# Second pair's scores and exponents ahead of the first pair's gates, and the last pair's products over both batches

## The edit

The second pair's scores are written to the banks of the gates (`tailP`) while the first pair's attention runs, and their minima and exponents follow there. The queries for them are made by VectorE, by batch, from the bias in PSUM (before: by GpSimd, from a copy in SBUF), and x and f of the second pair are loaded by batch. The first pair's gates wait for the last of the second pair's exponents. The last pair's near products and adds are made over both batches. The output product of the last pair, its squares, scale, finish and store go by halves of a batch, and epsilon comes in as one more column of the squares. All engines' orders are arranged anew; TensorE starts with 13 spins.

```diff
+            def next_queries(b):
+                dve.wait_ge(c_next_ps, 1)
+                dve.wait_ge(xT_in[NB + b], 16)
+                dve.tensor_tensor(xTs[1][:, b], tailP[:, 0, of(b)].unsqueeze(1).to_broadcast([P, CT, S]), xTs[1][:, b],
+                                  ALU.subtract).then_inc(q_next, 1)
...
                 def scores(b):
-                        pe.wait_ge(q_pool, 1)
-                        pe.wait_ge(kT_in[NB], 16)
-                        pe.wait_ge(x2_dv, 2 * b + 2)
+                        pe.wait_ge(q_next, b + 1)
+                        pe.wait_ge(kT_in[NB + b], 16)
+                    dst = attP[:, b] if s < 0 else tailP[:, 1 - b]
...
                 def first_gates(b):
                     if b == 0:
                         pe.wait_ge(w_low[0], 1)
-                        pe.wait_ge(c_bias, 1)
+                        pe.wait_ge(prob_sb, PAIRS * NB * ST)
...
                 def exps(b):
+                    src = attP[:, b] if s < 0 else tailP[:, 1 - b]
                     for t in range(ST):
-                        act.activation(prob[:, b, t, :], attP[:, b, t * S:(t + 1) * S], ACT.Exp,
+                        act.activation(prob[:, b, t, :], src[:, t * S:(t + 1) * S], ACT.Exp,
...
                 def sum_far_rows(b):
-                    need(dve, near_pool, NADD * (1 if s == PAIRS - 1 else b + 2))
+                    need(dve, near_pool, NADD * s)
...
+                def output_half(b, t):
+                    need(pe, sg_dv, (s - 1) * 2 + b + 1)
+                    pe.wait_ge(eps_dv, b + 1)
+                    at = slice(b * S + t * P, b * S + (t + 1) * P)
+                    for k in range(CT):
+                        ins = pe.matmul(half(b, t), soma[:, pa, k, at], WoF[:, k, :], start=(k == 0), stop=(k == CT - 1))
+                    ins.then_inc(o_ps, 1)
...
+                def finish_half(b, t):
+                    q = b * ST + t
+                    dve.scalar_tensor_tensor(
+                        out=y[:, pa, b, t, :], in0=y[:, pa, b, t, :], scalar=rstd[:, s - 1, q:q + 1],
+                        in1=x2b[:, pa, b, t, :], op0=ALU.mult, op1=ALU.add).then_inc(y_dv, 1)
...
             first.attend(0)
             first.attend(1)
...
             first.turn_x2(0)
-
-            spin(tailP[:, 1])
             first.turn_x2(1)
-            second.scores(0)
+            second.scores(1)
+
+            spin()
+            spin()
             first.first_hidden(0)
+            second.turn_prob(0)
             first.first_hidden(1)
             first.first_gates(0)
...
-            last.near_rows(0, 0)
-            last.near_rows(0, 1)
+            second.gate_sums(1)
+            last.near_unit(0)
+            last.near_unit(1)
             second.far_rows(0)
-            last.near_rows(0, 2)
-            last.near_rows(0, 3)
+            last.near_unit(2)
+            last.near_unit(3)
```

More of the change, by code:

```diff
@@ L164, in build @@
         negHalf = sb("negHalf", [P, NB * ST])
+        squares = sb("squares", [P, NB * ST, D + 1])
         rstd = sb("rstd", [P, PAIRS, NB * ST])
@@ L257, in build, with half @@
         scaled_dv, y_dv = sem("scaled_dv"), sem("y_dv")
+        eps_dv = sem("eps_dv")
+        def half(b, t, n=0):
+            return (nearP[t] if b == 0 else attP[:, t])[:, 0:D + n]
         def need(eng, s, value):
@@ L514, in _ @@
             keys_low(0)
-            gate_weights()
[L516 to L522, removed]
+            keys_low(1)
+            near_powers(12)
+            hidden_weights_low()
+            mods_weights()
+            first.residual_beta()
+            gate_weights_low(0)
+            soma_weights_low()
+            gate_weights_low(1)
+            gate_weights()
+            next_keys_low()
             near_powers(14)
-            next_keys_low()
-            soma_weights_low()
-            first.residual_beta()
+            near_low(12)
+            near_low(14)
             first.leaving(0)
-            near_low(12)
+            first.leaving(1)
+            second.add(3)
             both_weights_low()
-            second.add(3)
-            near_low(14)
-            first.leaving(1)
             second.add(4)
@@ L540, in _ @@
             second.add(11)
+            second.leaving(0)
             second.add(12)
@@ L544, in _ @@
             second.add(15)
[L545 to L552, removed]
             second.leaving(1)
[L554 to L557, removed]
             second.residual_beta()
[L559 to L563, removed]
-            last.inverse_root(0)
[L565 to L574, removed]
+            last.add(3)
+            last.add(4)
+            last.add(5)
+            last.add(6)
+            last.add(7)
+            last.add(8)
+            last.add(9)
+            last.add(10)
+            last.add(11)
+            last.add(12)
+            last.add(13)
+            last.add(14)
+            last.add(15)
+            last.inverse_root(0)
             last.inverse_root(1)
-            final.inverse_root(0)
-            final.inverse_root(1)
+            final.inverse_root_half(0)
+            final.inverse_root_half(1)
+            final.inverse_root_half(2)
+            final.inverse_root_half(3)
         @block.scalar
@@ L752, in squares_rows, with squares_half @@
                         q = b * ST + t
-                        act.activation((prob if s == PAIRS - 1 else kn)[:, b, t, :], tail[:, b, t * D:(t + 1) * D], ACT.Square,
+                        act.activation(prob[:, b, t, :], tail[:, b, t * D:(t + 1) * D], ACT.Square,
                                        scale=D ** -0.5, accum_out=var[:, s - 1, q:q + 1]).then_inc(sq_act, 1)
+                def squares_half(b, t):
+                    q = b * ST + t
+                    need(act, o_ps, NB + q + 1)
+                    act.activation(squares[:, q, :], half(b, t, 1), ACT.Square, scale=D ** -0.5,
+                                   accum_out=var[:, s - 1, q:q + 1]).then_inc(sq_act, 1)
                 def context_high(b):
@@ L878, in _ @@
             near_high(3)
+            keys_high(0)
+            first.exps(0)
             near_high(4)
-            keep_leave()
-            soma_weights_high()
+            near_high(5)
+            near_high(6)
+            first.prob_high(0)
+            first.exps(1)
+            keys_high(1)
+            keep_leave()
+            first.prob_high(1)
+            near_high(7)
+            near_high(8)
+            second.exps(0)
+            near_high(9)
+            hidden_weights_high()
             gate_weights_high()
-            near_high(5)
+            near_high(10)
             first.x2_high(0)
             first.x2_high(1)
-            near_high(6)
+            soma_weights_high()
             first.x2_whole(0)
+            near_high(11)
             first.x2_whole(1)
-            next_keys_high()
+            second.exps(1)
             first.context_high(0)
             first.first_hidden_gelu()
-            near_high(7)
+            first.context_high(1)
             first.first_hidden_high()
[L894 to L897, removed]
+            next_keys_high()
+            second.prob_high(0)
             first.first_mods_tanh(0)
@@ L901, in _ @@
             first.first_mods_high(1)
-            near_high(11)
             first.gate_tanh(0)
@@ L905, in _ @@
             first.first_keep_mods(0)
-            second.exps(0)
-            second.exps(1)
+            first.first_keep_mods(1)
+            both_weights_high()
             near_high(12)
-            second.prob_high(0)
-            first.first_keep_mods(1)
-            first.first_turned_mods(0)
+            near_high(13)
             second.prob_high(1)
-            second.soma_gelu(0)
-            near_high(13)
             near_high(14)
-            both_weights_high()
             near_high(15)
             second.x2_high(0)
+            first.first_turned_mods(0)
             second.x2_whole(0)
+            far_rows()
             first.first_turned_mods(1)
-            second.soma_gelu(1)
+            second.soma_gelu(0)
             second.keep_gated(0)
@@ L924, in _ @@
             second.x2_high(1)
+            second.context_high(0)
             second.x2_whole(1)
-            second.context_high(0)
+            second.soma_gelu(1)
+            second.context_high(1)
             second.hidden_gelu()
-            second.context_high(1)
             second.hidden_high()
             second.context_put(0)
+            second.mods_tanh()
+            second.mods_high()
+            second.keep_mods()
             second.context_put(1)
-            second.mods_tanh()
-            second.keep_mods()
+            second.keep_turned_mods()
             second.gate_tanh(0)
-            second.mods_high()
             second.gate_tanh(1)
-            second.keep_turned_mods()
             centred_output()
+            last.soma_gelu(0)
+            last.tanh_rows(0)
             last.keep_gated(0)
-            last.tanh_rows(0)
```

(218 more changed lines are left out.)

336 lines of the change are left out of this document (133 added, 203 removed).

## The program it belongs to

```python
# L0: attention with a bias per batch on the queries (S = D = 256)
q = x + braak_embed[stage][:, None, :]
x = x + softmax(q @ f.T) @ f
# L1: gated, modulated and decayed sums over positions
ctx = causal_ema(x, tau_ctx)
wg = sigmoid(concat([x, ctx]) @ Wg.T + bg);  gated = x * wg
mod = 0.5 + sigmoid(gelu(x @ Wn1.T + bn1) @ Wn2.T + bn2)      # 64 traces
traces = [causal_ema(gated * mod[..., d], tau[d]) for d in range(64)]
temporal = sum(traces[d] * softmax(blend, axis=0)[d])
gate = sigmoid(temporal @ Wtemp.T + btemp)
soma = gelu(x @ Wsoma.T + bsoma)
out = (soma * gate) @ Wout.T
x = x + (out - mean(out)) / sqrt(var(out) + 1e-5) * gamma + beta
```

## Baseline

| what | value |
|---|---|
| time, median of 3 runs | 108.64 us (108.51 to 111.25) |
| the profiled execution | 108.94 us, span of its slowest core 107.2 us |
| TensorE busy, whole span | 94.1 us (88%) |
| VectorE / ScalarE / GpSimd busy, whole span | 76.6 / 56.3 / 65.2 us |
| 37 to 66 us: TensorE / VectorE busy | 27.87 / 28.29 of 29 us |
| 66 to 80 us: TensorE / VectorE busy | 14.00 / 9.66 of 14 us |
| 80 to 96 us: TensorE / VectorE busy | 15.31 / 11.16 of 16 us |
| TensorE's granted clock | 0.99 to 1.00 in every stretch |

### One profiled run, no edit

The page is one execution under the profiler, slowest core; times in us unless marked ns, Lnnn a source line. Parts: engine busy times, 40 slices in busy tenths (PEclk is TensorE's granted clock), DMA queues, the critical chain, the costliest instruction groups (busy, mean ns, idle before and its releaser), DMA issues.

```text
span 107.2 us, 1783 instructions; the slowest of 8 cores (105.6 to 107.2 us)
## 1 busy us (share of the span) xinstructions
PE 94.1 (88%) x553; PEld 78.7 (73%) x553; DVE 76.6 (71%) x166; ACT 56.3 (53%) x146; POOL 65.2 (61%) x81
## 2 busy tenths in 40 slices
PE   0559999999998999998899999999999999969900
PEld 0145787879988567887588999989888889948600
DVE  0056222877989999999999999963579895434780
ACT  4108946999999957996252965015200307033330
POOL 6000099609998003299989888688987498770330
PEclk9999999999999999999999999999999999999999
DMA  2879999980000000000000000000000000002132
GB/s 55 194 190 317 294 261 361 301 248 34 0 3 0 0 0 0 6 0 0 0 0 0 0 3 0 6 0 0 0 0 9 0 0 0 0 0 98 54 141 98
DMA packets 3056, 7.16 MB, mean 67 GB/s; under 512 B 354, under 2 KB 488, under 8 KB 3048
## 3 DMA queue, kind: packets, MB, share of 16 engines
q1 hardware_dynamic: 3048, 7.06, 21.8%
HBM read 6.01 MB, written 1.05 MB: 66 GB/s over the span
## 4 chain that ended last, share of the span: by engine, by line
PE 45%; DVE 19%; ACT 10%; POOL 9%; issue 8%; DMA 4%; POOLq 1%; SPq 1%; DVEq 1%; ACTq 0%
POOL acc L469 8%; PE attP L1066 5%; PE nearP L1049 4%; DMA stI<-in_stage 4%; PE tailP L1118 3%; PE attP L1108 3%; PE recP L1144 3%; PE nearP L1035 3%; PE tailP L1283 3%; DVE near L1520 3%; ACT near L632 2%; DVE prod L1549 2%; PE tailP L974 2%; PE nearP L960 2%; PE tailP L1108 2%
## 5 line engine op out<-in xcount | busy, mean ns | idle before, releaser
L469 POOL TENSOR_TENSOR acc<-acc,prod 128x416 f32<-128x416 f32 (+12 forms) x26 | 16.7, 642 | 6.2 <-POOL acc L469 3.4
L1569 DVE TENSOR_TENSOR prod<-nearP,gT 128x480 f32<-128x480 f32 (+14 forms) x30 | 12.0, 420 | 5.8 <-PE nearP L1049 4.3
L459 POOL TENSOR_TENSOR acc<-acc,prod 128x832 f32<-128x832 f32 (+12 forms) x13 | 14.6, 1124 | 1.9 <-POOL acc L459 1.5
L1049 PE MATMUL nearP<-ms,near 128*128 128x128 f32 (+4 forms) x64 | 11.9, 303 | 0.0
L1549 DVE TENSOR_TENSOR prod<-nearP,gT 128x448 f32<-128x448 f32 (+11 forms) x22 | 10.6, 515 | 0.4 <-PE nearP L1035 0.2
L1049 PEld LDWEIGHTS nearP<-ms,near 128*128 128x128 f32 x64 | 9.4, 190 | 1.2 <-DVE prod L1569 0.3
L492 POOL TENSOR_TENSOR lv<-mN,leave 128x512 f32<-128x512 f32 x4 | 5.4, 1358 | 7.4 <-ACT mN L806 7.4
L438 POOL TENSOR_TENSOR knl<-kn,knh 128x512 fp32r<-128x512 f32 x2 | 2.5, 1262 | 11.2 <-ACT knh L673 11.2
L1035 PE MATMUL nearP<-ms,near 128*128 128x256 f32 (+4 forms) x32 | 8.6, 356 | 0.2
L974 PE MATMUL tailP<-still 128*128 128x512 bf16 x17 | 5.9, 451 | 3.0 <-DVE still L1464 3.0
L1144 PE MATMUL recP<-gn,lv 128*128 128x256 f32 x32 | 8.0, 381 | 0.0
(11 more groups left out here) (217 smaller groups left out, 293.2 us busy)
## 6 DMA issues: line engine op xcount, KB each, us to landing
out<-y SPq DMA_DIRECT2D x4, 256.0 KB, 2.0
prod<-in_weights SPq DMA_DIRECT2D x1, 640.0 KB, 8.3
xT<-in_x_chn SPq DMA_DIRECT2D x2, 256.0 KB, 3.7
kT<-in_f_chn SPq DMA_DIRECT2D x2, 256.0 KB, 5.9
kn<-in_f_pos SPq DMA_DIRECT2D x2, 256.0 KB, 6.5
gT<-in_x_chn SPq DMA_DIRECT2D x1, 512.0 KB, 9.4
xn<-in_x_pos SPq DMA_DIRECT2D x2, 256.0 KB, 11.0
y<-in_f_chn SPq DMA_DIRECT2D x1, 512.0 KB, 11.6
```

The lines of the kernel that those rows point to most:

```text
L459: pool.tensor_tensor(d, d, src, ALU.add).then_inc(near_pool, 1)
L469: pool.tensor_tensor(d, d, src, ALU.add).then_inc(near_pool, 1)
L1049: ins = pe.matmul(p[:, t * n:(t + 1) * n], near[:, j, t * P:(t + 1) * P], ms[:, pr, of(b)].rearrange("p (c k) -> p c k", k=CH)[:, :, 0:k], ...
L1569: dve.tensor_tensor(dst, src, gv, ALU.mult).then_inc(near_dv, 1)
```

## Expected

After a front with ScalarE and VectorE nearly full, TensorE was the limit nearly to 95 us, VectorE beside it up to 66. Terms 0.7 - 3.3 - 1.0 - 0.9 - 1.0 = -5.5 us, about 5 kept: 103.5 us, range 101.0 to 106.5.

## Measured

Change in run time: -5.7%.

The changed kernel takes 102.86 us (median; 101.66 to 102.92) where the kernel before took 108.95 us beside it: a ratio of 0.943, 95% interval 0.933 to 0.952. The profiled execution is the quickest of its four, 101.66 us, with a span of 99.8 us on its slowest core.

What follows compares the result with a forecast made beforehand.

Steps and rivals of the forecast that it cites:

- The front: Up to the first near product: the second pair's added work was to start the products 0.7 us later.
- the added work: Front: 1.9 us of exponents on ScalarE, some 3.5 us on VectorE, most fitting in gaps ahead of 20 us.
- The first pair: Stage behind the front: probabilities turned partly in the front, in place of spins, about -1.0 us.
- the turned probabilities: TensorE: turning probabilities partly in the front instead of spins was to save about 1.0 us.
- The last pair: Last pair's products and adds: wide matmuls -3.3 us on TensorE, and the temporal product's 0.89 us wait gone.
- the saving on the products: Last pair on TensorE: 32 wide matmuls (8.6 us) in place of 64 narrow ones (11.9 us), -3.3 us.
- The end: Behind the last add: 256 columns instead of 512, half the finish and squares, no epsilon add, -1.0 us.
- both temporal products behind the last add: End: both batches' temporal products wait for the last add, at no cost if TensorE is busy until then.
- the wait of 0.89 us: Last temporal product's wait: to go, as GpSimd's 13 wide adds (14.6 us) should end ahead of TensorE.
- The saving at the very end: Final steps on 256 columns instead of 512, with half the finish and squares and no epsilon add: -1.0 us.

## Afterwards

### Why the prediction was right about the time, and where its steps missed

**The time.** 103.5 us was forecast, with 101.0 to 106.5 us as the range, and 102.86 us was measured. Faster was right, and the size nearly so. The main cause of the gain is two parts of the change, of the same size within their intervals of over 1 us. One is the last pair's products over both batches: alone in the old kernel they gave 107.08 us for 109.27 us, and with them put back to one batch at a time 3.6 us of the gain went. The other is the second pair's scores and exponents, taken out of the stretch where VectorE and TensorE are full: with them put back, and the orders that go with them, the kernel took 105.81 and 106.76 us, by the ratio 3.5 us more, of which 2.3 us lie between the first near product and the last add, on every core. Four stages are told apart here: the front, up to VectorE's first near product; the first pair, up to the last pair's first product; the last pair, up to GpSimd's last add into `acc`; and the end. As medians over the cores, the front gave 2.0 us, the first pair 1.8 us and the last pair 4.5 us, and the end cost 0.9 us.

**The front: wrong in its sign.** The prediction added 5.4 us of work for ScalarE and VectorE, let most of it fit into early gaps, and put the first product 0.7 us later. Most of it did fit: VectorE's busy time ahead of 20 us rose from 6.40 to 11.43 us. But the first product came 2.0 us earlier (34.6 against 36.6 us). The step that failed is that it priced the added work and not the new start: the first scores began at 8.50 us instead of 11.18 us. The work was priced too high as well: up to the first product VectorE was busy for 24.4 us, 2.5 us more than before and not 3.5 (one of the two minima had stood there already), and ScalarE for 28.0 us, no more than before (28.1). TensorE's 12 spins, matmuls on zeros at the start, had a part in the earlier start but none in the time: with 3 of them the first product came 1.1 us later at the median, and the kernel took 102.41 us. How the rest of the 2.0 us divides among the new orders and loads was not tried. On the slowest core the added work does stand in the way: a query of the second pair waited for a load that landed at 13.37 us, and the first pair's second minimum, whose scores had ended at 12.73 us, began behind it at 14.07 us.

**The first pair: right in kind, too small.** Only the turned probabilities were counted, 1.0 us of TensorE, and only a part of them was thought to leave. The stage lost 1.8 us, and it grew by 2.4 us with the attention put back. Some of this is the shift of one multiplication by the gate (0.68 us of VectorE) across the stage's end, so the two pairs' stages together say more: 57.9 us before, 57.0 us with the attention moved and the last pair by batch, 53.9 us with the attention back and the last pair wide, and 51.6 us with both. So the move is worth 1.0 us beside the old last pair and 2.3 us beside the wide one (1.9 us against the old kernel with the wide pair alone, 53.6 us). The term that was mis-sized is this 1.0 us: all of the turned probabilities left the stage, TensorE had 1.6 us less to do in the two stages than with the attention put back, and VectorE's minimum, inverses and low part (1.6 us in the first pair's stage, where it is busy for 24.15 of 25.11 us) were left out, though the prediction had priced them for the front. Which of the two engines makes the time was not tried.

The move has a second effect that the prediction did not see: the exponents now run ahead of the first function that needs ScalarE's other table, so there are two table loads of 1283 ns where there were four. The Trainium skill ("ScalarE: Activation LUTs", What ACT_TABLE_LOAD costs) states about 1283 ns for the load, and these traces agree. It also states a drain that brings a switch to about 2.66 us. In the kernel before, ScalarE's rows around one switch are these:

```profile
35.57 0.41 ACT L801 COPY thM<-recP 128x256 f32<-128x256 f32 x1
35.99 1.28 ACT L694 ACT_TABLE_LOAD   x1
37.29 0.48 ACT L694 ACTIVATE prob<-attP,negmax 128x256 f32<-128x256 f32 x1
```

The copy ended at 35.98 us and the exponent began at 37.29 us, so this switch cost 1.31 us, and the measurement decides. What the two loads are worth in the kernel's time was not tried.

**The last pair: right size, other terms.** TensorE limits this stage, as was said: it was busy for 30.91 of 31.02 us and is for 26.55 of 26.55 us. The stage lost 4.5 us; 3.3 + 0.9 us had been forecast. But the saving on the products is 2.9 us (11.9 us of TensorE before, 9.0 us after), not 3.3, because the first pair's 8.6 us was taken for the last pair's. Most of the rest is the first batch's temporal product (1.9 us of TensorE), which left the stage: it had run beside the second batch's last adds, and now has to wait for them.

**The end: wrong that the temporal product moves for nothing.** The prediction said that both temporal products behind the last add cost nothing if TensorE is busy until then. TensorE was busy until then, and the end still grew by 1.8 us when the wide pair was put into the old kernel alone (13.5 against 11.7 us). Work carried from one side of an event to the other is not saved. Nor did the wait of 0.89 us go; it is 0.66 us, since GpSimd's adds do not end ahead of TensorE. They run back to back from 70.99 to 87.29 us with 0.17 us between them, and the last far products end at about the same time. The saving at the very end, 1.0 us by working on halves, was right: with whole batches put back the end took 13.5 us, with halves 12.6 us.

**Why the sum still came out.** The front (-2.0 for +0.7) and the first pair (-1.8 for -1.0) were better than forecast by 3.5 us, the end (+0.9 for -1.0) was worse by 1.9 us, and the last pair came out close (-4.5 for -4.2). That errors of opposite sign left the total so near is in part luck. The medians of the stages sum to 7.4 us, but the time fell by 6.1 us: the profiled execution was the quickest of four, and in the other three the slowest core had a span of about 101 us instead of 99.8. Some of the gain thus seems lost to cores whose front is late; of those other executions there is no trace. One cause of late fronts is shown, a load of gamma and beta that lands as late as 24.9 us and holds GpSimd ahead of the gate weights, but moving that operation alone left the time at 102.66 us. The traces point to one more, on the slowest core of the changed kernel and of that run: the second pair's query that waits for its load (landed at 13.37 and 13.31 us) ahead of the first pair's minimum. No run moved it.

### What to carry to other kernels

When work is moved out of a full stretch, price it on every engine that is full there, not only on the busiest by its share; here TensorE and VectorE both were, and only TensorE was priced. Two changes to neighbouring stretches need not add up: the moved scores and exponents were worth 1.0 us beside the old last pair and 2.3 us beside the wide one. When moved work waits for a load, look at what stands behind it in its engine's order. When a split stage is joined, list what ran beside its second half: the joined form saves work (2.9 us here) and moves that overlap behind the last step (1.8 us here), and cutting the final steps finer gives back a part (0.9 us). And cut traces at events that both kernels have, on all cores, and see that the same work stands ahead of them: stages that agree within 0.4 us across cores settle what device times with intervals of 1% leave open.

### What was not expected of the hardware

VectorE and GpSimd held each other up when both added from SBUF. In the old kernel with the wide last pair alone, one core's timeline has these rows:

```profile
67.23 2.54 POOL L482 TENSOR_TENSOR lv<-mN,leave 128x512 f32<-128x512 f32 x2
...
68.59 2.18 DVE L1511 TENSOR_TENSOR acc<-acc,prod 128x960 f32<-128x960 f32 x1
...
69.71 3.33 POOL L466 TENSOR_TENSOR x2b<-x2n,gamma_beta 128x1024 f32<-128x1024 f32 x1
```

VectorE's add of 960 columns took 2.18 us, where an add of this size took 1.15 us in the kernel before, and GpSimd's add of beta took 3.33 us instead of 2.39. VectorE's add ended at 70.77 us, 1.0 us after GpSimd's second product; GpSimd's ended at 73.04 us, 2.3 us after that. Each took about its usual time from the end of the other. The Trainium skill ("SBUF — State Buffer", Who interferes with whom) states that a VectorE instruction with two SBUF inputs contends with a GpSimd instruction that reads SBUF, that the ports they share are an exclusive lock, and that issue order decides which of the two blocks; these rows agree.
